# Attention sums by DMA, values projected first, placing in twos, and maxima of two PSUM banks per instruction

## The diff under test

It has five parts. (1) `flip_sums` and `spread_inverses` leave TensorE: a DMA gathers a unit's sums to 128 partitions by 16, VectorE takes the inverses, and two DMAs store them to device memory and load them back spread over the rows. (2) The two value projections come between the first two and the last two projections of queries and keys, in banks of `score_ps`. (3) Placings come two at a time after every 4 tiles of maxima, in a new order, so that the first tiles need only the first half of the keys. (4) The freed PSUM bank joins the ring of the maxima (3 banks become 4), and one VectorE instruction takes the maxima of two banks; the turned maxima use a place of the same ring. (5) The copy of the turned maxima moves from VectorE to ScalarE, `LEAD` goes from 44 to 48, and the order of heads and of score and maximum matmuls within a step changes.

```diff
-    BANKS = 3
-    LEAD = STEPS + 12
+    BANKS, MAX_BANKS = 3, 4
+    LEAD = STEPS + 16
...
-    SIDES = ((KEY, 0), (KEY, 1), (QUERY, 1), (QUERY, 0))
-    PLACED = [(i, j) for j in range(GROUPS) for i in range(3)] + [(3, j) for j in range(GROUPS)]
+    COPY_AT = (TURN_AT - LEAD) % STEPS
+    INVERT_AT = STEPS - 8
+    SIDES = ((KEY, 0), (QUERY, 1), (KEY, 1), (QUERY, 0))
+    PLACED = [(0, 0), (1, 0), (0, 1), (1, 1), (0, 2), (1, 2), (2, 0), (2, 1), (2, 2), (0, 3), (1, 3), (2, 3)]
+    PLACED += [(3, j) for j in range(GROUPS)]
+    FIRST, BATCH_OF = 3, 2
+    MOVES = [(0, 0), (1, 0), (0, 1), (1, 1)] + [(t, side) for t in range(2, len(PLACED)) for side in range(2)]
-    SCORE_HEADS, MAX_HEADS = (0, 2, 1, 3), (2, 0, 3, 1)
+    SCORE_HEADS, MAX_HEADS = (2, 0, 3, 1), (0, 2, 1, 3)
...
+        ring = []
+        for m in range(max(SCORES, (UNITS + 1) * STEPS)):
+            if m % STEPS == TURN_AT and m >= STEPS:
+                ring += [("turn", m // STEPS - 1), ("gap", m // STEPS - 1)]
+            if m < SCORES:
+                ring.append(("max", m))
...
+            def gather_sums(u):
+                sp.wait_ge(out_read, u + 1)
+                if u >= 2:
+                    sp.wait_ge(inverted_ready, u - 1)
+                sp.dma_start(by_token[:, u % 2], outs[HD::P // GH, u % 2]).then_inc(gathered[u % 2], 16)
+            def spread_inverses(u):
+                sp.wait_ge(inverted_ready, u + 1)
+                if u >= 2:
+                    sp.wait_ge(attended_ready, u - 1)
+                sp.dma_start(inverse_rows[u % 2].rearrange("(p c) -> p c", p=P), inverted[:, u % 2]).then_inc(stored[u % 2], 16)
+                sp.wait_ge(stored[u % 2], (u // 2 + 1) * 16)
+                by_head = inverse_rows[u % 2].rearrange("(h o t) -> h o t", h=GH, o=1)
+                sp.dma_start(inverses[:, u % 2], by_head.broadcast_to([GH, P // GH, N])).then_inc(inverses_loaded[u % 2], 16)
...
-            for u in range(1, UNITS):
-                move_shift(u)
+            move_shift(1)
+            for u in range(1, UNITS):
+                gather_sums(u - 1)
+                spread_inverses(u - 1)
+                if u + 1 < UNITS:
+                    move_shift(u + 1)
+            gather_sums(UNITS - 1)
+            spread_inverses(UNITS - 1)
...
-            def keep_inverses(u):
-                act.wait_ge(misc_done, nth("spread", u))
...
-                nc.scalar.activation(inverses[:, u % 2], misc_ps[:], ACT.Copy).then_inc(inverses_ready, 1)
+            def copy_shift(u):
+                act.wait_ge(turn_done, u + 1)
...
+                nc.scalar.activation(shift_t[:, u % 2], max_ps[0:SHIFTS * GH, bank_of("turn", u)], ACT.Copy).then_inc(shift_copied, 1)
...
-                        if u > 0 and (kb, h) == (OUT_AT, 1):
+                        if u > 0 and (kb, h) == (0, GH - 1):
                             read_out(u - 1)
-                        if u > 0 and (kb, h) == (SPREAD_AT + 1, 1):
-                            keep_inverses(u - 1)
+                        if u + 1 < UNITS and kb * GH + h == COPY_AT:
+                            copy_shift(u + 1)
...
             for m in range(SCORES):
-                u, hh, qb, keys = tile_at(m)
-                dve.wait_ge(max_done, m + 1)
-                nc.vector.tensor_reduce(half_max[:, u % 2, hh, qb, keys:keys + 1], max_ps[:, m % BANKS], AX.X, ALU.max).then_inc(max_read, 1)
+                u, qb, keys, at = tile_at(m)
+                if m % 2:
+                    bank = bank_of("max", m)
+                    dve.wait_ge(max_done, m + 1)
+                    nc.vector.tensor_reduce(half_max[:, u % 2, qb, keys, at - 1:at + 1], max_ps[:, bank - 1:bank + 1], AX.X, ALU.max).then_inc(max_read, 1)
                 if m % STEPS == STEPS - 1:
                     split(u)
-                if u > 0 and m % STEPS == TURN_AT - BANKS:
-                    copy_shift(u - 1)
...
+                if m % STEPS == INVERT_AT and u >= 2:
+                    invert(u - 2)
...
+            def ring_free(what, n):
+                position = ring.index((what, n))
+                if position < MAX_BANKS:
+                    pe.wait_ge(angled, len(SIDES))
+                else:
+                    before, number = ring[position - MAX_BANKS]
+                    pe.wait_ge(max_read if before == "max" else shift_copied, (number // 2 if before == "max" else number) + 1)
...
-            for i in range(len(SIDES)):
-                project(i)
+            project(0)
+            project(1)
+            project_values(0)
+            project_values(1)
+            project(2)
+            project(3)
...
             for m in range(LEAD):
                 beside(m)
-                if m % 2 and m // 2 < len(BETWEEN):
-                    what, n = BETWEEN[m // 2]
-                    (place_rows if what == "place" else project_values)(n)
+                if m % 4 == 3:
+                    for t in range(more, min(more + BATCH_OF, len(PLACED))):
+                        place_rows(t)
+                    more += BATCH_OF
...
                     for at, h in enumerate(SCORE_HEADS):
                         n = u * STEPS + kb * GH + at
+                        if at % 2:
+                            beside(n + LEAD)
...
-                        beside(n + LEAD)
+                        if at % 2 == 0:
+                            beside(n + LEAD)
...
-                    if kb == FLIP_AT and u > 0:
-                        flip_sums(u - 1)
-                    if kb == SPREAD_AT and u > 0:
-                        spread_inverses(u - 1)
             apply(UNITS - 1, CPB - 1)
-            flip_sums(UNITS - 1)
-            spread_inverses(UNITS - 1)
```

More of the change, by code:

```diff
@@ L160, in tile_at @@
             if u == 0:
-                half, i = divmod(i, STEPS // 2)
-                return u, MAX_HEADS[2 * half + i % 2], i // 4, i // 2 % 2
-            return u, MAX_HEADS[i % GH], i // GH // 2, i // GH % 2
+                return u, i // 2 % UQ, i // 16, i // 8 % 2 * 2 + i % 2
+            return u, i // GH // 2, i // GH % 2, i % GH
         def rows_of(h):
@@ L172, in moved, with ready_for, place_bank, bank_of @@
             return 1 + max(at for at, move in enumerate(MOVES) if move[0] == t)
[L175 to L180, removed]
+        def ready_for(u):
+            return max(moved(t) for t, (i, j) in enumerate(PLACED) if i < 3 and j == u)
+        def place_bank(t):
+            return (t + 2) % BANKS
+        ring = []
[4 more added lines that the diff above has]
+                ring.append(("max", m))
+        def bank_of(what, n):
+            return ring.index((what, n)) % MAX_BANKS
         @block.sync
@@ L295, in _ @@
             read_placed(*MOVES[1])
+            read_placed(*MOVES[2])
             take_high(3)
-            for t, side in MOVES[2:2 * FIRST]:
+            for t, side in MOVES[3:]:
                 read_placed(t, side)
[L299 to L304, removed]
+            copy_shift(0)
             for u in range(UNITS):
@@ L342, in split @@
             def split(u):
-                part = [shift[:, u % 2, :, s].rearrange("p q h -> p h q") for s in range(SHIFTS)]
+                part = [shift[:, u % 2, :, s] for s in range(SHIFTS)]
                 halves = half_max[:, u % 2]
-                dve.wait_ge(max_read, (u + 1) * STEPS)
-                nc.vector.tensor_tensor(full_max[:], halves[:, :, :, 0], halves[:, :, :, 1], ALU.max).then_inc(chain, 1)
+                dve.wait_ge(max_read, (u + 1) * STEPS // 2)
+                nc.vector.tensor_tensor(full_max[:], halves[:, :, 0], halves[:, :, 1], ALU.max).then_inc(chain, 1)
                 dve.wait_ge(chain, 2 * u + 1)
@@ L352, in split, with invert @@
                                                op0=ALU.mult, op1=ALU.subtract).then_inc(shift_ready, 1)
-            def copy_shift(u):
-                dve.wait_ge(misc_done, nth("turn", u))
+            def invert(u):
+                dve.wait_ge(gathered[u % 2], (u // 2 + 1) * 16)
                 if u >= 2:
[L358 to L365, removed]
-            for m in range(SCORES):
-                u, hh, qb, keys = tile_at(m)
-                dve.wait_ge(max_done, m + 1)
-                nc.vector.tensor_reduce(half_max[:, u % 2, hh, qb, keys:keys + 1], max_ps[:, m % BANKS], AX.X, ALU.max).then_inc(max_read, 1)
+                    dve.wait_ge(stored[u % 2], u // 2 * 16)
+                nc.vector.reciprocal(inverted[:, u % 2], by_token[:, u % 2]).then_inc(inverted_ready, 1)
+            for m in range(SCORES):
+                u, qb, keys, at = tile_at(m)
[3 more added lines that the diff above has]
+                    nc.vector.tensor_reduce(half_max[:, u % 2, qb, keys, at - 1:at + 1], max_ps[:, bank - 1:bank + 1], AX.X, ALU.max).then_inc(max_read, 1)
                 if m % STEPS == STEPS - 1:
                     split(u)
-                if u > 0 and m % STEPS == TURN_AT - BANKS:
-                    copy_shift(u - 1)
[L375 to L380, removed]
```

(54 more changed lines are left out.)

59 lines of the change are left out of this document (27 added, 32 removed).

## The computation

```python
q = x @ wq.T + bq; k = x @ wk.T + bk; v = x @ wv.T + bv   # each to 16 heads x 8
q = q * cos + rotate_half(q) * sin
k = k * cos + rotate_half(k) * sin
scores = jnp.einsum('bhqd,bhkd->bhqk', q, k) / jnp.sqrt(jnp.float32(hd))
attn = jax.nn.softmax(scores, axis=-1)
out = jnp.einsum('bhqk,bhkd->bhqd', attn, v)
return out.transpose(0, 2, 1, 3).reshape(b, s, d) @ wo.T + bo
```

## Baseline

| what | before |
|---|---|
| time, median of 3 runs (lowest to highest) | 470.09 us (469.15 to 470.14) |
| the profiled execution | 468.85 us |
| its span on the slowest core | 467.1 us (the 8 cores: 457.7 to 467.1) |
| TensorE (PE) busy | 398.5 us, 85% |
| VectorE (DVE) busy | 274.2 us, 59% |
| ScalarE (ACT) busy | 247.9 us, 53% |
| granted TensorE clock, mean of the slowest core | 0.882 |

### One profiled run, no edit

One profiled execution on the slowest core, in us unless ns is written; L12 is line 12 of the kernel. 1 busy time (PEld: TensorE's weight loads), 2 busy tenths in 40 slices (PEclk: granted clock), 3 DMA queues, 4 the chain that ended last, 5 costly groups with the idle time before them and its releaser, 6 DMA issues. The chain is left out here.

```text
span 467.1 us, 6664 instructions; the slowest of 8 cores (457.7 to 467.1 us)
## 1 busy us (share of the span) xinstructions
PE 398.5 (85%) x2458; PEld 237.0 (51%) x2458; DVE 274.2 (59%) x594; ACT 247.9 (53%) x477; POOL 75.7 (16%) x96
## 2 busy tenths in 40 slices
PE   3699999898998989898988878867999999994772
PEld 1244453333333434343332346555999999993531
DVE  0855688888888788888820004344544455686335
ACT  1455617666667666667676622415545534652332
POOL 3600000001010110601010131223333324222000
PEclk9955558999999999999999879979999999995755
DMA  6000027100000000000000000000000000000000
GB/s 169 0 0 0 1 87 245 48 0 3 2 1 2 1 2 1 1 1 4 1 4 0 1 2 0 0 2 0 1 1 1 1 2 0 1 1 1 0 0 22
DMA packets 7298, 7.16 MB, mean 15 GB/s; under 512 B 2689, under 2 KB 5409, under 8 KB 7138
## 3 DMA queue, kind: packets, MB, share of 16 engines
q1 hardware_dynamic: 6402, 5.62, 4.0%
q10 hardware_dynamic: 864, 1.12, 0.8%
HBM read 6.34 MB, written 0.26 MB: 14 GB/s over the span
## 5 line engine op out<-in xcount | busy, mean ns | idle before, releaser
L369 DVE TENSOR_REDUCE b_half_max<-b_max_ps 128x1 f32<-128x512 f32 x256 | 159.3, 682 | 31.3 <-PE b_max_ps L432 31.3
L312 ACT ACTIVATE b_early<-b_score_ps 128x512 f32<-128x512 f32 x256 | 135.3, 603 | 71.4 <-PE b_score_ps L509 70.8
L432 PE MATMUL b_max_ps<-b_k,b_q 64*128 64x512 f32 x256 | 101.3, 516 | 6.8 <-DVE b_half_max L369 5.7
L509 PE MATMUL b_score_ps<-b_q,b_k 64*128 64x512 f32 x256 | 93.4, 457 | 13.7 <-ACT b_early L312 13.6
L509 PEld LDWEIGHTS b_score_ps<-b_q,b_k 64*128 64x128 f32 x256 | 42.4, 190 | 84.5 <-ACT b_early L312 66.5
L485 PE MATMUL b_out_ps<-b_early,b_v 128*9 128x512 f32 x512 | 69.4, 615 | 2.6 <-ACT b_outs L282 2.6
L432 PEld LDWEIGHTS b_max_ps<-b_k,b_q 64*128 64x128 f32 x256 | 43.8, 204 | 25.3 <-DVE b_half_max L369 20.2
L222 POOL TENSOR_TENSOR held_attended<-b_outs,a_xt 128x512 f32<-128x512 f32 x8 | 10.2, 1281 | 233.1 <-ACT a_xt L288 233.1
L1050 DVE SCALAR_TENSOR_TENSOR d_state<-d_state,held_keep,d_ps 128x512 f32<-128x512 f32 x14 | 10.5, 748 | 30.6 <-PE d_ps L1127 29.6
L889 ACT ACTIVATE d_qkv<-d_ps 128x256 f32<-128x256 f32 x32 | 11.9, 382 | 29.7 <-DVE d_by_sin L962 29.7
L363 DVE RECIPROCAL b_by_token<-b_misc_ps 128x16 f32<-128x16 f32 x8 | 2.1, 258 | 36.4 <-PE b_misc_ps L456 36.4
(11 more groups left out here) (175 smaller groups left out, 557.9 us busy)
## 6 DMA issues: line engine op xcount, KB each, us to landing
b_wqkv<-in_wqkv SPq DMA_DIRECT2D x1, 1536.0 KB, 6.6
b_early<-in_cos ACTq DMA_DIRECT2D x2, 256.0 KB, 7.1
a_xt<-in_xT SPq DMA_DIRECT2D x2, 256.0 KB, 6.9
b_early<-in_sin ACTq DMA_DIRECT2D x2, 256.0 KB, 8.4
b_q<-b_shift_t SPq DMA_DIRECT2D x32, 4.0 KB
held_w<-in_w SPq DMA_DIRECT2D x2, 256.0 KB, 6.7
held_residual<-in_x SPq DMA_DIRECT2D x1, 512.0 KB, 3.9
a_w<-in_w SPq DMA_DIRECT2D x2, 128.0 KB, 5.3
```

The lines of the kernel that those rows point to most:

```text
L312: nc.scalar.activation(probs[:, n % PROBS], score_ps[:, n % BANKS], ACT.Exp, scale=float(1.0 / np.sqrt(np.float32(HD)))).then_inc(probs_re ...
L369: nc.vector.tensor_reduce(half_max[:, u % 2, hh, qb, keys:keys + 1], max_ps[:, m % BANKS], AX.X, ALU.max).then_inc(max_read, 1)
L432: nc.tensor.matmul(max_ps[:, m % BANKS], q[rows_of(hh), pair_of(j, hh), first:first + P], k_[rows_of(hh), pair_of(j, hh), keys * N:(keys + ...
L509: nc.tensor.matmul(score_ps[:, n % BANKS], k_[rows_of(h), pair_of(j, h), kb * P:(kb + 1) * P], q[rows_of(h), pair_of(j, h), half * N:(half ...
```

## Forecast, written ahead of the run

TensorE's single order was taken to set the pace from the first scores to the last unit, VectorE and the score banks close behind; 17 + 6 + 7 - 4 = 26 us gained gave 444 us, 433 to 457 in 8 of 10 cases.

## On the chip

Faster: a run takes 7.7% less time than it did.

The changed kernel took 440.84 us in the median of 4 runs (432.72 to 455.34), beside 469.62 us for the kernel before (468.77 to 470.14). In two of its runs two or all four cores of one die were granted a lower clock than the rest; without these its runs (434.45 and 432.72 us) stand to those of before as 0.9229, 95% interval 0.9178 to 0.928: about 36 us less, 433.4 us. The profiled execution took 434.45 us, with a span of 432.6 us on the slowest core.

What follows compares the result with a forecast made beforehand.

Steps and rivals of the forecast that it cites:

- the loss by the DMAs: End of the last unit: three chained DMAs, put at 7 to 8 us, replace 3.3 us, a loss of 4 us.
- Sums off TensorE: Steady part: flip (1.05 us) and spread (1.06 us) leave TensorE's order, about 2.1 us a unit, 17 us over 8 units.
- Steady blocks of four steps: Some 60 blocks: VectorE needing at most 2.48 us, losing a copy, and the new matmul order give 0.1 us each, 6 us.
- The step that failed: First scores to last unit: TensorE's single order sets the pace; VectorE, 2.48 of 2.71 us, and three score banks close behind.
- Before the first score: Early values and maxima on half the keys bring the first exponential from 67.90 to about 60: 7 us, 12 if clock holds.
- The way to end slower: Steady part: clock at 0.50 for some 60 us, or paired ring stalling every turn; about 474 us; slower given 0.06.

## Looking back

### Why the prediction was right in its direction and total, and what it had wrong

The forecast was 444 us, 433 to 457 us; 440.84 us was measured in the median of all runs, and about 433.4 us by the ratio of 0.9229, which is at the lower end of the range. The direction, the gain and the loss by the DMAs were argued rightly; two gains were credited to the wrong part of the change. By stretches of the slowest core the forecast had 7 us before the first score, 17 + 6 = 23 us from there to the end of the last unit and 4 us lost at the end; measured were 13.3, 27.3 and 6.0. That the middle figure came out near is partly luck, since it has too much for the sums and too little for the blocks.

**The main cause of the 36 us is the fourth PSUM bank for the maxima, together with the sums leaving TensorE.** With three banks a maximum matmul waits until VectorE has read the tile three places before it. In the changed kernel with one VectorE instruction per bank and every maximum held back again to this distance, the stretch from the first exponential to the last copy of an output took 183.8 us instead of 176.0 (cores 0 of the two profiles). With that distance before the first score alone, the kernel took 442.75 us, against 436.53 with a distance of four, and half of its cores then placed at 1.2 GHz. That is 8 us and 6 us for the bank, at most some 14 us together: they are read from two kernels on different chips and so not sure to add up, and the 8 us are the bank's price in the new order of matmuls: with the shorter distance a block took 2.8 us there, where the fourth maximum holds the fourth score back, and not the 2.71 of before. The sums by DMA alone, in the kernel before, took 9.0 us off. The values first alone took 3.8 us off the kernel before; put back among the placings in the changed kernel they cost 1.8 us. These three make 25 to 27 us at most. The other 9 to 11 us were not isolated one by one: the start on half the keys, about 1 to 2 us of the joint instruction, the copy of the turned maxima on ScalarE, the new place of the output's copy, the longer lead and what the parts do together are in the rest.

**Sums off TensorE, forecast 17 us inside and 4 us lost at the end.** The mechanism held: with this part alone seven units took 160.2 us instead of 174.6, 2.1 us a unit, which is what the flip and the spread had measured. The size was off twice. The last unit's flip and spread were counted inside as well as at the end, so 14.4 us, not 17, were there to gain. And the end of the last unit grew from 3.28 to 9.25 us, 6 us instead of 4 (on the other cores it took 8.5 to 8.8 us). The 7 to 8 us that the forecast gave the three DMAs stood on no row. The gather takes 1.8 us, the store 1.4, and the load that spreads the inverses 5.7 us (234.49 to 240.18). During that load the 16 DMA engines are hardly used (windows of the changed kernel; the last two columns are their busy share and GB/s):

```profile
235.00:239.50 4.50, 0.00 (x0) 0.00 (x0) 0.00 (x0) 0.00 (x0) 0.00 (x0) 0.50 0.18 57
```

A share of 0.18 is the work of 2.9 engines. The Trainium skill, "DMA: Bandwidth & Descriptors", section "Rules for kernel authors", says that an outermost dimension of fewer than 16 confines a DMA to at most that many engines; the source of this load is split by 4 heads first, and the row agrees with it.

**Steady blocks of four steps, forecast 0.1 us each, 6 us in all, by a shorter VectorE reduction and the new order of matmuls.** An ordinary block did lose 0.13 us (2.58 instead of 2.71), but the cause was wrong. With the old order put back a block still took 2.59 us, and with one instruction per bank the product with the values still began 1.61 us into the block, against 1.74 before. In the profile of before the fourth maximum started 0.13 us after the fourth score, at 156.78 us, just after VectorE had read the block's first maximum (from 156.04, about 0.62 us), whose bank it needs with three banks. The step that failed was to take TensorE's order as the pace, with VectorE at 2.48 of 2.71 us close behind it, without asking which bank a matmul was waiting for; the row of that maximum shows no idle time ahead of it, so nothing in the profile named the wait. The size was off too: beside the sums, seven units gained 10.3 us and not 6. The ordinary blocks make only about 0.65 of 2.1 us a unit. The rest lies in three longer blocks of each unit, which the forecast had not priced: with the sums alone moved these took 3.14 (the copy of the output), 3.05 (the split of the maxima) and 4.26 us (their turn), in the changed kernel 2.58, 2.76 and 3.69. Of these only the first has its wait named: with the sums alone moved, the product there waits 0.35 us for the copy of the output, and the change puts that copy at another place among the exponentials. Which part of the change shortened the others was not tested.

**Before the first score, forecast 7 us, 12 if the clock holds.** Measured were 13.3 us on the slowest cores, and there the clock held while placing; on three others it fell for some us and came back. The forecast credited the early values and the start on half the keys. The early values alone are not enough, nor are both together: the first maximum started no earlier than before (22.4 to 25.8 us, against 22.1 to 24.1), and the gain lies between it and the first exponential. The values first alone gave 3.8 us and lost the clock on all 8 cores, and in the kernel before, values and new order together gave 3.7 us (471.53 beside 475.19) and lost it on 7 of 8. With the distance of three tiles put into the changed kernel, 12 of 16 cores stayed at 0.50 through the placing; with four, none of 40 did. The start on half the keys still has its worth: with TensorE made to wait until all sides were split, the changed kernel took 439.52 us. The kernel before shows what the clock alone is worth. Two of its 8 cores, running the same program with a mean clock of 0.906 instead of 0.882, came to the first exponential at 58.4 and 58.1 us, five others at 66.6 to 67.9 and one at 64.2. Core 1 while placing, where the slowest core shows 0.50 (time, busy us of TensorE, its weight loads, VectorE, ScalarE and GpSimd, then the clock):

```profile
24.00:40.00 16.00, 16.00 (x48) 7.81 (x46) 9.32 (x15) 8.99 (x14) 0.00 (x0) 0.69 0.00 0
```

Looking at all cores of the profile of before, and not at the slowest alone, would have shown that 8 us or more hung on the clock, and that a change gains them only by holding it on all 8 cores.

**The way to end slower** that was named, a clock that falls to 0.50 in the steady part or a ring that stalls at every turn, did not come: the clock is 1.00 from 60 to 230 us on all cores, though at 0.50 from 48 to 54 us, just before; and a block with a turn takes 3.69 us instead of 2.58 once per unit (134.64 to 138.33 us, first score to first score), less than the 4.26 to 4.28 it took before.

What stays open is why a distance of three lets the clock stay down. TensorE's recorded busy time does not tell it: from 32 to 36 us, a core that kept 1.00 with a distance of three was busy for 3.36 of 4 us and one that stayed at 0.50 for 3.91.

### What to carry to other kernels

A ring of buffers whose length is less than the number of tiles in a block can put a wait inside every block (here 0.13 us of 2.71), and that wait may stand under another one in the profile: ask for each matmul which bank it needs and who reads it last. Where several cores run one program and the slowest counts, compare the granted clock and the starts of all cores before costing a stretch at the clock of one. A chain of DMAs that hides behind the work of the next unit stands bare after the last one; cost it there, DMA by DMA.

### What the runs showed of the hardware that was not expected

TensorE stayed at 1.2 GHz although it was busy: in the kernel before, the slowest core ran all of 16 us at 0.50 with 16.00 us busy, and did not return to 1.00 before about 74 us, some 50 us after the fall, which followed 4 us with 1.46 us busy. The Trainium skill, "TensorE: Matmul & The Clock Gate", Part 1, calls the slow state the default and says that activity releases it. The fall after little work agrees with that, and so does the return in the changed kernel with a wait added before the first placing (0.71, 0.87, then 1.00 within some 8 us); the 50 us at 0.50 do not, as far as the recorded busy time tells what the chip counts.

The same program kept the clock on some cores and lost it on others in one execution: 4 and 4 with a distance of three tiles before the first score, 32.5 against about 41 us.

One VectorE maximum over two banks took 1,219 ns in the mean, against 682 for one bank; run back to back, four tiles took 2.36 us jointly and 2.48 us singly.
